# A four-layer graph-attention kernel: TensorE's round of layer 0 moves to the head of a loading beat, and slope and mask follow their spread one round sooner

## The chip, the cores and the metric

The kernel runs on one core of one Trainium2 chip, in one launch. The metric is the device time in microseconds. Three runs of the kernel before gave 914.55, 916.22 and 916.83 us; the median is 916.22 us. Times below that are counted "from the span's start" belong to one profiled execution.

## What is computed

There are 4096 nodes with 64 features, and a dense 0/1 adjacency matrix of 4096 x 4096 int32 (64 MB), very unevenly filled: the first rows have many neighbours and the last have few. Four graph-attention layers follow each other; each ends in a residual sum and a layer norm. Cut to what matters, one layer is:

```
Wh = x @ W
e  = (Wh @ a_src)[:, None] + (Wh @ a_dst)[None, :]
e  = leaky_relu(e)                       # slope 0.2 or 0.01
p  = softmax(where(adj > 0, e, -big), axis=1)
h  = p @ Wh                              # elu in layers 0, 2 and 3, a bias in layer 1
x  = layernorm(x + h)
```

## The kernel before, in words

**The sparse lists.** The matrix is read once, in 32 tiles of 128 rows (2 MB each). Of each tile the kernel makes, for each row, a list of its neighbours; after that all layers work on the lists alone. Lists are packed into 85 chunks of 128 slots. For each chunk GpSimd issues one indirect DMA (line 490) that gathers the rows of `table` (Wh and the two scores of each node) that the slots name, into `xg`.

**The loading beats.** While tiles are loaded, every engine goes through beats t = 0 to 34, in the same order. In beat t ScalarE makes the mask of tile t (`make_mask`, line 783, 4096 columns). TensorE packs it into code words (`pack`, 32 small products at line 567 behind one at 565, into one of two banks). VectorE takes the first eight words of every row (`first_round`, line 969). Tiles come in ten batches of one to four. For a batch b whose last tile is that of beat L, VectorE's `list_words` is in beat L (its `degb`, lines 1039 and 1042, is what TensorE's `first_slots`, line 578, waits for), `mark_slots` in L+1, `list_columns` in L+2, and in L+3 TensorE's `lists` (lines 599 and 600) and VectorE's `pick_neighbours`, which ends in `index` (line 1157) and so releases the gathers of that batch. `first_slots` lies in beats 0, 4, 8, 11, 15, 19, 23, 27, 29 and 31 (`TOP_AT`), `lists` in beats 7, 8, 11, 14, 18, 22, 26, 30, 32 and 34 (`PICK_AT`).

**Layer 0 runs inside the beats.** From beat 10 on, each engine also runs round i = t - 10 of layer 0. A round handles, for each stage of the pipeline, the segment (up to four chunks) that is i minus the stage's lag in order. The lags of layer 0 before the change are: spread 0, slope 1, mask 2, exp 4, turn 5, copy_turned 6, aggregate 6, combine and elu 7, center and rstd 8, scale 9, turn_x 10. What the stages are:

- `spread` (TensorE, lines 621 and 624) puts the gathered scores of a segment on all rows of a bank. There are two such banks: it waits until the segment two before it is masked.
- `slope` (ScalarE, line 795) writes the sloped score; `mask_scores` (VectorE, line 1172) joins both and takes the maximum (lines 1180 and 1181, once the last segment of a tile is there); `exponentials` (ScalarE, line 804) waits for that maximum.
- `turn` (TensorE, line 641) transposes, `copy_turned` (ScalarE, line 814) copies to SBUF, `aggregate` (TensorE, line 655) sums over neighbours. The first `aggregate` of a group of four tiles waits for `agg_read`, which `combine` of the group before it (VectorE, lines 1188 to 1204) gives. `combine` waits for the last `aggregate` of its own group.
- Then come the norm (lines 1215 to 1247) and the projection for the next layer (lines 520 to 537).

The 36 segments of layer 0 are, in order: eight of two chunks (tiles 20 to 27), three of four chunks (tile 0), 4 + 2 (tile 1), 4 + 1 (tile 2), five of four or three chunks and so on. Groups end at segments 3, 7, 15, 19, 23, 27, 31 and 35, so `combine` is in rounds 10, 14, 22 and so on, which are beats 20, 24 and 32.

**The order inside a beat** sets what waits for what, since every engine takes its instructions in order. TensorE: `pack(t)`, `lists`, the round, `first_slots`. ScalarE: `make_mask(t)`, then the round (copy_turned, slope, exp, rstd, elu). VectorE: the round (mask, combine, scale, center), then `first_round(t)`, `mark_slots`, `pick_neighbours`, `list_columns`, `list_words`. After beat 34, rounds 25 to 48 run without beats; after them come layers 1 to 3, whose rounds take a whole tile at a time.

Of the kernel before, what the change touches and what calls it, by code (L numbers as in the profile page):

```python
# [16 lines left out]
ALU = mybir.AluOpType  # L17
# [15 lines left out]
EPS = 1e-5  # L33
MASKED = -1e30
FLOOR = -1e20

BITS = 16
WORDS = N // BITS
# [55 lines left out]
GROUP = 4  # L94
# [44 lines left out]
def group_end(l, g):  # L139
# [8 lines left out]
WAIT_SEGS = max(SEGN) - 1  # L148
LAG = [{stage: lag + (WAIT_SEGS if l == 0 and stage not in ("spread", "slope", "mask") else 0)
        for stage, lag in LAG_TILE.items()} for l in range(LAYERS)]  # L150
ROUNDS = [len(STEPS[l]) + max(LAG[l].values()) for l in range(LAYERS)]
FIRST_TURN = 25


# [10 lines left out]

def segs(l, stage, i):

    p = i - LAG[l][stage]
    return STEPS[l][p] if 0 <= p < len(STEPS[l]) else ()


def group_of(l, stage, i):

    p = i - LAG[l][stage]
    if stage in ("turn_x", "copy_x", "project", "copy_wh", "own"):
        at = p + LAG[l]["turn_x"]
        return GROUP_ORDER[l][TURN_X_AT[l].index(at)] if at in TURN_X_AT[l] else None
    return GROUP_ORDER[l][GROUP_STEP[l].index(p)] if p in GROUP_STEP[l] else None


# [20 lines left out]
WIDE_AT = {2: 0, 3: 1, 4: 2}  # L201
PICK_AT = [[b for b in range(len(BATCHES)) if (LAST[b] + 3 if b else 8) == t] for t in range(BEATS)]
PICK_ORDER = [b for t in range(BEATS) for b in PICK_AT[t]]
ROUND_START = 10
OVER_ROUND = 30
SLOPE_BEAT = 7

# [1 line left out]
def rounds_at(t):  # L209

    return [t - ROUND_START] if t >= ROUND_START else []

# [17 lines left out]
def gat_kernel(nc, x_in, adj, adj_t, weights, bias, consts, out):  # L230
    with ExitStack() as ctx:
# [285 lines left out]
        def _(pe):  # L517
# [162 lines left out]

            done_rounds = 0
            for t in range(BEATS):
                if t < TILES:
                    pack(t)
                    if 1 <= t <= GROUPS // 2:
                        project_rows(2 * t - 2, 0)
                        project_rows(2 * t - 1, 0)
                    if t == 0:
                        pe.wait_ge(x_loaded, 16)
                    if t < GROUPS // 2:  # L690
                        turn_rows(2 * t, 2 * t, xt_copied, 2 * t)
                        turn_rows(2 * t + 1, 2 * t + 1, xt_copied, 2 * t)
                for b in PICK_AT[t]:
                    lists(b)
                if t == SLOPE_BEAT + 1:
                    sum_rows(0)
                for i in rounds_at(t):
                    run_round(0, i)
                    done_rounds = i + 1
                for b in TOP_AT[t]:  # L700
                    first_slots(b)
            for i in range(done_rounds, ROUNDS[0]):
# [193 lines left out]
        def _(v):  # L896
# [286 lines left out]
            def combine(l, g):  # L1183
# [11 lines left out]
                    link(t)  # L1195
                src = den[:, :] if several else seg_sum[:, SEG0[k0]:SEG0[k0] + GROUP]

                link(nc.vector.tensor_tensor(den[:, :], src, lonely[:, k0:k0 + GROUP], ALU.add))
                link(nc.vector.reciprocal(den[:, :], den[:, :]))
                for j in range(GROUP):  # L1200
                    t = nc.vector.scalar_tensor_tensor(  # L1201
# [256 lines left out]
```

## Time and profile before

| | |
|---|---|
| median of three runs | 916.22 us (914.55 to 916.83) |
| the profiled execution, its own time | 919.09 us |
| its span, first to last instruction | 917.0 us |
| loading, up to the end of beat 34 | 0 to about 296 us |
| rest of layer 0 | to about 336 us |
| layers 1, 2 and 3 | 336 to 917 us, each about 194 us on average, in which 85 gathers are issued 1.25 us apart |
| busy: TensorE, VectorE, ScalarE, GpSimd | 416.5, 409.7, 365.2, 322.4 us |
| mean granted TensorE clock | 0.728 |

How to read it: the shares of the whole span say little here, since the loading stretch and the layers have different limits. The stretch in question is 85 to 336 us, and there one has to follow each engine's order by hand: which instruction of a beat is late, and who stands behind it. In the rows, a number in brackets is the idle time of the engine before an instruction, and after the arrow stands what ended it; "remote" means that the profile found no instruction that did. "Issue" is idle time in which the engine waited for nothing that the profile shows.

### The profile page before, as it was taken

To read this page: it belongs to the slowest core of one execution; us is meant where nothing else is said; L and a number is where in the kernel's file an instruction comes from. 1 tells how busy PE (TensorE), PEld (TensorE's weight loads), DVE (VectorE), ACT (ScalarE), POOL (GpSimd) and SP (SyncE) were. 2 spreads that over 40 slices of the span, in tenths; PEclk is the share of its full clock that TensorE was granted. 3 is DMA by queue.
4 is the path that set the end of the run, shared out by engine and by line. 5 is a ranking of instruction groups with operands and counts; after the bars stand their busy time and mean duration, and the time that the engine had idled before them with its cause. 6 is when DMAs were issued, how large, how long until landed. Compare 5 with 4: busy or idle time off the path is not lost.

```text
span 917.0 us, 11117 instructions
## 1 busy us (share of the span) xinstructions
PE 416.5 (45%) x3558; PEld 366.7 (40%) x3558; DVE 409.7 (45%) x1867; ACT 365.2 (40%) x797; POOL 322.4 (35%) x344
## 2 busy tenths in 40 slices
PE   2543443446766842000398533101888241106984
PEld 1432332435665732000397523101887131005873
DVE  3884584676777840000158621000289300000787
ACT  2773563446773820000377510100488100102774
POOL 0005414324314037777000427775001467770000
PEclk9999999955656955555599756555699555555987
DMA  8999676557811111222000112221000112220000
GB/s 322 406 346 357 211 278 215 202 185 275 317 67 16 34 32 27 27 28 27 4 2 21 24 28 27 27 28 21 1 13 23 30 26 27 27 28 4 13 18 21
DMA packets 22085, 86.75 MB, mean 95 GB/s; under 512 B 6851, under 2 KB 12102, under 8 KB 17798
## 3 DMA queue, kind: packets, MB, share of 16 engines
q1 hardware_dynamic: 10102, 73.39, 20.8%
q0 software_dynamic: 10880, 11.51, 9.4%
q10 hardware_dynamic: 1040, 1.08, 0.3%
q8 instruction: 31, 0.51, 0.2%
q14 instruction: 32, 0.26, 0.1%
HBM read 80.58 MB, written 5.37 MB: 94 GB/s over the span
## 4 chain that ended last, share of the span: by engine, by line
another core or an unknown queue 27%; DVE 14%; PE 13%; issue 9%; ACT 5%; DMA 1%; POOL 1%; ACTq 0%; DVEq 0%
PE bank L655 6%; PE bank L624 3%; DVE num L1201 3%; PE bank L641 2%; DVE arena L1172 2%; ACT arena L795 1%; DVE stats L1226 1%; ACT arena L804 1%; ACT arena L814 1%; DVE lone L1188 1%; DVE mean_var L1229 1%; PE bank L621 1%; PE bank L535 1%; POOL xg L490 1%
## 5 line engine op out<-in xcount | busy, mean ns | idle before, releaser
L490 POOL DMA_INDIRECT xg<-table,index x340 | 322.2, 948 | 504.1 <-DMA table<-wh 265.1
L1172 DVE CUSTOM_DVE_ANT_0 arena<-bank,arena 128x256 f32<-128x256 f32 (+3 forms) x108 | 53.8, 499 | 346.4 <-ACT arena L795 178.3
L795 ACT ACTIVATE arena<-bank,sloped_own 128x256 f32<-128x256 f32 (+3 forms) x108 | 57.9, 537 | 300.3 <-remote 188.8
L621 PE MATMUL bank<-off_row,wall 128*128 128x256 bf16 (+3 forms) x144 | 52.6, 365 | 194.6 <-issue 126.1
L624 PE MATMUL bank<-packed,xg 128*128 128x128 f32 x744 | 139.3, 332 | 2.2 <-issue 2.0
L624 PEld LDWEIGHTS bank<-packed,xg 128*128 128x128 f32 x744 | 130.5, 245 | 7.2 <-issue 4.1
L783 ACT ACTIVATE arena<-arena,half 128x4096 bf16<-128x4096 int32 x32 | 118.3, 3701 | 26.1 <-remote 13.3
L641 PE MATMUL bank<-packed,arena 128*128 128x128 f32 x279 | 56.7, 316 | 110.7 <-ACT arena L814 95.4
L655 PE MATMUL bank<-xg,arena 128*128 128x64 f32 x558 | 88.1, 301 | 33.7 <-ACT arena L814 30.8
L621 PEld LDWEIGHTS bank<-off_row,wall 128*128 128x128 bf16 x144 | 21.8, 151 | 196.6 <-issue 155.9
L655 PEld LDWEIGHTS bank<-xg,arena 128*128 128x128 f32 x558 | 81.2, 219 | 42.6 <-ACT arena L814 37.7
L641 PEld LDWEIGHTS bank<-packed,arena 128*128 128x128 f32 x279 | 39.3, 164 | 115.2 <-issue 100.7
L814 ACT COPY arena<-bank 128x256 f32<-128x256 f32 (+3 forms) x108 | 44.9, 423 | 46.7 <-remote 43.2
L804 ACT ACTIVATE arena<-arena,neg_max 128x256 f32<-128x256 f32 (+3 forms) x108 | 60.9, 565 | 2.9 <-DVE neg_max L1181 2.9
L567 PE MATMUL bank<-packer,arena 128*128 128x11 bf16 x1024 | 37.8, 173 | 32.7 <-issue 32.7
L567 PEld LDWEIGHTS bank<-packer,arena 128*128 128x128 bf16 x1024 | 32.8, 103 | 45.1 <-issue 45.1
L795 ACT ACTIVATE score<-bank,sloped_own 128x256 f32<-128x256 f32 (+3 forms) x36 | 19.3, 537 | 64.7 <-remote 36.9
L969 DVE MAX8 top<-bank 128x8 f32<-128x256 f32 (+1 forms) x33 | 13.8, 421 | 65.3 <-remote 46.5
L655 PE MATMUL bank<-xg,slots 128*128 128x64 f32 x186 | 34.7, 333 | 6.0 <-DVE num L1201 4.7
L655 PEld LDWEIGHTS bank<-xg,slots 128*128 128x128 f32 x186 | 33.4, 259 | 8.0 <-DVE num L1201 5.6
L535 PE MATMUL bank<-wx_pair,xt 128*128 128x132 f32 x128 | 29.1, 366 | 14.0 <-ACT wh L752 10.6
L535 PEld LDWEIGHTS bank<-wx_pair,xt 128*128 128x128 f32 x128 | 23.1, 254 | 17.5 <-issue 11.7
(137 smaller groups left out, 658.0 us busy)
## 6 DMA issues: line engine op xcount, KB each, us to landing
arena<-in_adj_t SPq DMA_DIRECT2D x32, 2048.0 KB
xg<-table,index POOLq DMA_INDIRECT x340
table<-wh SPq DMA_DIRECT2D x24, 132.0 KB, 1.7
table<-wh ACTq DMA_DIRECT2D x1, 1056.0 KB
x<-in_x SPq DMA_DIRECT2D x1, 1024.0 KB, 10.8
out_x<-x SPq DMA_DIRECT2D x8, 128.0 KB, 1.9
slot_row<-in_c_slot_row SPq DMA_DIRECT2D x1, 384.0 KB, 10.5
packed<-in_c_packed SPq DMA_DIRECT2D x1, 352.0 KB
```

Source lines behind the costliest of these rows:

```text
L490: pool.indirect_dma_start(out=xg[:, c, :], out_offset=None, in_=table[l][0:rows, :], in_offset=bass.IndirectOffsetOnAxis(ap=index[:, c:c + ...
L535: t = nc.tensor.matmul(dst[:, 2 * j * WX:2 * (j + 1) * WX], xt[:, n % 2, j * P:(j + 1) * P], wx_pair[:, l, :, :].rearrange("p a f -> p (a ...
L567: ins = nc.tensor.matmul(codes[:, c * w:(c + 1) * w], masks[:, t % 2, c * P:(c + 1) * P], packer[:, :], start=False, stop=(c == TILES - 1))
L621: nc.tensor.matmul(bank[:, 0:m * P], wall[:, :], off_row[:, at:at + m * P], start=True, stop=False)
L624: t = nc.tensor.matmul(bank[:, c * P:(c + 1) * P], tcol_wide(xg[:, c1 + c, TCOL:TCOL + 1]), ident[:, :], start=False, stop=(c == m - 1))
L641: t = nc.tensor.transpose(turned_ps[turned_bank(n)][:, c * P:(c + 1) * P], scores(l, n)[:, c * P:(c + 1) * P], ident[:, :])
L655: t = nc.tensor.matmul(agg[:, (k % GROUP) * F:(k % GROUP + 1) * F], slots(l, n)[:, c * P:(c + 1) * P], xg[:, FIRST[k] + c0 + c, 0:F], star ...
L783: nc.scalar.activation(masks[:, t % 2, :], arena[:, t % 3, :], ACT.Sign, bias=half[:, :]).then_inc(mask_made, 1)
L795: nc.scalar.activation(scores(l, n)[:, 0:m * P], score_ps[n % len(score_ps)][:, 0:m * P], ACT.Relu, bias=sloped_own[:, k:k + 1], scale=ALP ...
L804: nc.scalar.activation(s, s, ACT.Exp, bias=neg_max[:, k:k + 1], accum_out=seg_sum[:, q:q + 1]).then_inc(exped, 1)
L814: nc.scalar.copy(slots(l, n)[:, 0:m * P], turned_ps[turned_bank(n)][:, 0:m * P]).then_inc(turned_copied, 1)
L1172: nc.vector.tensor_tensor_reduce(out=y, in0=score_ps[n % len(score_ps)][:, 0:m * P], in1=y, scale=1.0, scalar=MASKED, op0=ALU.add, op1=ALU ...
```

## The change

TensorE's round moves from behind `lists` to the head of the beat, in front of `pack(t)`. For rounds 0 to 21 of layer 0 (`LOAD_ROUNDS` = 22, beats 10 to 31) other lags hold: slope 0 instead of 1, mask 1 instead of 2, copy_turned 5 instead of 6; the lags of all other stages up to scale come out as before (exp 4, turn 5, aggregate 6, combine 7, and so on). From round 22 on the old lags hold again, and a stage leaves out in round 22 what it did in round 21 already. The orders of ScalarE and VectorE inside a beat stay. In `combine` of all layers the sum of `den` and `lonely` (line 1198) becomes one that first raises `den` to at least 1e-30.

```
-LAG as before for all rounds
+LOAD_LAG = {"spread": 0, "slope": 0, "mask": 1, "exp": 2, "turn": 3, "copy_turned": 3, "aggregate": 4,
+            "combine": 5, "elu": 5, "center": 6, "rstd": 6, "scale": 7}
+LOAD_LAG = {stage: lag + (WAIT_SEGS if stage not in ("spread", "slope", "mask") else 0) for stage, lag in LOAD_LAG.items()}
+ROUND_START = 10
+LOAD_ROUNDS = TILES - ROUND_START
+def step_of(l, stage, i):
+    if l == 0 and i < LOAD_ROUNDS:
+        return i - LOAD_LAG[stage] if stage in LOAD_LAG else None
+    p = i - LAG[l][stage]
+    return None if l == 0 and stage in LOAD_LAG and p + LOAD_LAG[stage] < LOAD_ROUNDS else p

 (TensorE's beats)
             for t in range(BEATS):
+                for i in rounds_at(t):
+                    run_round(0, i)
+                    done_rounds = i + 1
                 if t < TILES:
                     pack(t)
...
                 if t == SLOPE_BEAT + 1:
                     sum_rows(0)
-                for i in rounds_at(t):
-                    run_round(0, i)
-                    done_rounds = i + 1
                 for b in TOP_AT[t]:
                     first_slots(b)

 (combine)
-                link(nc.vector.tensor_tensor(den[:, :], src, lonely[:, k0:k0 + GROUP], ALU.add))
+                link(nc.vector.scalar_tensor_tensor(out=den[:, :], in0=src, scalar=TINY, in1=lonely[:, k0:k0 + GROUP],
+                                                    op0=ALU.max, op1=ALU.add))
```

`WAIT_SEGS` is 2, `TILES` is 32 and `TINY` is 1e-30. `segs` and `group_of` now ask `step_of` for the segment of a round.

## Rows read from the trace of the kernel before

**Rows 1.** The page, part 1: busy time, share of span, instructions of each engine.
```profile
PE 416.5 (45%) x3558; PEld 366.7 (40%) x3558; DVE 409.7 (45%) x1867; ACT 365.2 (40%) x797; POOL 322.4 (35%) x344
```
**Rows 2.** Busy time by stretch, beats 9 to 33 (stretch, length, engines, clock, DMA share, GB/s).
```profile
85.00:295.00 210.00, 111.39 (x1309) 94.65 (x1310) 140.53 (x564) 110.85 (x117) 71.04 (x74) 0.78 0.58 203
```
**Rows 3.** Waits of VectorE, 85 to 340 us (waits for: us in total, times, longest).
```profile
DVE top L969 <- remote: 46.5, 8, 13.1
DVE top L969 <- PE bank L567: 8.5, 6, 4.3
```
**Rows 4.** Timeline of GpSimd, first and last gather of beat 22's batch (start, us, engine).
```profile
210.91 0.94 POOL L490 DMA_INDIRECT xg<-table,index  x1 [20.14 <-DVE index L1157]
...
222.72 0.94 POOL L490 DMA_INDIRECT xg<-table,index  x1 [0.30 <-issue]
```
**Rows 5.** Timeline of TensorE in the same stretch: pack(23), first_slots(23), pack(24).
```profile
212.11 1.02 PE L567 MATMUL bank<-packer,arena 128*128 128x11 bf16 x32
...
217.40 0.16 PE L578 MATMUL bank<-degb,before 128*128 128x4 bf16 x1 [0.49 <-DVE degb L1042]
...
217.76 0.56 PE L567 MATMUL bank<-packer,arena 128*128 128x11 bf16 x16
...
225.10 0.37 PE L567 MATMUL bank<-packer,arena 128*128 128x11 bf16 x8 [1.23 <-issue]
```
**Rows 6.** Timeline of VectorE in the same stretch: beats 23 and 24.
```profile
215.85 0.43 DVE L969 MAX8 top<-bank 128x8 f32<-128x256 f32 x1 [4.61 <-remote]
...
217.08 0.17 DVE L1042 CAST degb<-deg 128x4 bf16<-128x4 f32 x1 [0.19 <-DVE key L979]
...
222.25 0.43 DVE L1188 TENSOR_TENSOR lone<-sum_wh,lonely 128x256 f32<-128x256 f32 x1 [1.18 <-remote]
...
223.16 0.86 DVE L1201 SCALAR_TENSOR_TENSOR num<-bank,den,lone 128x64 f32<-128x64 f32 x4
...
225.51 0.43 DVE L969 MAX8 top<-bank 128x8 f32<-128x256 f32 x1 [1.03 <-PE bank L567]
```
**Rows 7.** Timeline of ScalarE: an exponential of tile 0 in beat 22.
```profile
207.24 0.72 ACT L804 ACTIVATE score<-score,neg_max 128x512 f32<-128x512 f32 x1 [2.53 <-DVE neg_max L1181]
```
**Rows 8.** Timeline of TensorE, 258 to 292 us: first_slots(29), rounds 20 and 21.
```profile
265.99 0.16 PE L578 MATMUL bank<-degb,before 128*128 128x2 bf16 x1 [3.79 <-DVE degb L1042]
...
268.82 1.09 PE L641 MATMUL bank<-packed,score 128*128 128x128 f32 x4
269.71 0.53 PE L655 MATMUL bank<-xg,slots 128*128 128x64 f32 x2
...
270.35 1.49 PE L624 MATMUL bank<-packed,xg 128*128 128x128 f32 x6
...
273.94 1.81 PE L655 MATMUL bank<-xg,slots 128*128 128x64 f32 x8
```
**Rows 9.** Timeline of VectorE, 258 to 292 us: first_round(30), first_round(31), combine in round 22.
```profile
267.58 0.43 DVE L969 MAX8 top<-bank 128x8 f32<-128x256 f32 x1 [0.20 <-PE bank L567]
...
275.77 0.43 DVE L969 MAX8 top<-bank 128x8 f32<-128x256 f32 x1 [3.85 <-remote]
...
282.86 0.42 DVE L1188 TENSOR_TENSOR lone<-sum_wh,lonely 128x256 f32<-128x256 f32 x1 [3.55 <-remote]
```
**Rows 10.** Timeline of TensorE, 108 to 118 us: pack(12), then spread of round 2.
```profile
109.25 1.02 PE L567 MATMUL bank<-packer,arena 128*128 128x11 bf16 x32
...
111.74 1.06 PE L624 MATMUL bank<-packed,xg 128*128 128x128 f32 x4
```
**Rows 11.** Timeline of VectorE and GpSimd, 108 to 118 us: first_round(12), first gather.
```profile
108.56 0.94 POOL L490 DMA_INDIRECT xg<-table,index  x1 [8.00 <-DVE index L1157]
...
112.79 0.43 DVE L969 MAX8 top<-bank 128x8 f32<-128x256 f32 x1 [1.18 <-remote]
```
**Rows 12.** Groups of instructions: the sum of line 1198 and one of the new form.
```profile
L1244 DVE SCALAR_TENSOR_TENSOR stat<-stat,rstd 128x4 f32<-128x4 f32 x32 | 5.2, 163 | 1.1
...
L1198 DVE TENSOR_TENSOR den<-seg_sum,lonely 128x4 f32<-128x4 f32 x28 | 4.6, 163 | 1.0
```

More of the change, by code:

```diff
@@ L35 @@
 FLOOR = -1e20
+TINY = 1e-30
 BITS = 16
@@ L166, in segs @@
 def segs(l, stage, i):
-    p = i - LAG[l][stage]
-    return STEPS[l][p] if 0 <= p < len(STEPS[l]) else ()
+    p = step_of(l, stage, i)
+    return STEPS[l][p] if p is not None and 0 <= p < len(STEPS[l]) else ()
 def group_of(l, stage, i):
-    p = i - LAG[l][stage]
     if stage in ("turn_x", "copy_x", "project", "copy_wh", "own"):
-        at = p + LAG[l]["turn_x"]
+        at = i - LAG[l][stage] + LAG[l]["turn_x"]
         return GROUP_ORDER[l][TURN_X_AT[l].index(at)] if at in TURN_X_AT[l] else None
+    p = step_of(l, stage, i)
     return GROUP_ORDER[l][GROUP_STEP[l].index(p)] if p in GROUP_STEP[l] else None
@@ L203 @@
 PICK_ORDER = [b for t in range(BEATS) for b in PICK_AT[t]]
-ROUND_START = 10
 OVER_ROUND = 30
```

## The prediction

> **What bounds the kernel now.** I read the page's totals first: no engine is busy for even half of the span [rows 1], so the time lies in waits. The stretches come next. The change acts on rounds 0 to 24 of layer 0, which lie between beat 10 and beat 34, about 85 to 296 us; there VectorE is busy 140.5 of 210 us and is the fullest engine [rows 2]. So the question in each beat is what VectorE waits for. Its waits say it: nearly all are in front of `first_round` (line 969), which needs `pack` of the same beat: 46.5 us in 8 waits put down to "remote" and 8.5 us in 6 put down to TensorE [rows 3].
>
> Most of the "remote" ones are TensorE too, seen through gathers. The batch of beat 22 shows it. Its ten gathers run from 210.9 to 223.7 us [rows 4]. `pack(23)` was sent by 213.1 us, but VectorE goes on only at 215.85. `pack(24)` begins at 217.8, gets 16 of its 32 products out in 0.56 us, and then creeps: the last eight go at 225.1, 1.4 us after the last gather ended, and VectorE goes on at 225.5 [rows 5, 6]. 74 gathers run in this stretch, nearly all in seven batches like it [rows 2]. I call one a burst. A `pack` sent within some 2 us of its start is told 2.5 to 3 us late; whatever comes later is told when the burst ends. A burst is a fixed price as long as TensorE has sent nearly everything by its end.
>
> So VectorE's path is its own work, plus bursts, plus those places at which `pack` is late outside a burst.
>
> **What the change moves.** Between `lists(t)` and `pack(t+1)` TensorE did round t-10; now it does round t-9. That is the same position, and slope (ScalarE in beat t+1) and mask (VectorE in beat t+2) keep their distance to it, since their lags fall by one too. In most beats the change is thus only a renaming: another segment, the same waits. Four things are really different.
>
> 1. In beats in which a batch ends (11, 15, 19, 23, 27, 29), `first_slots` used to stand behind the round; now the next round stands behind `first_slots`, and `pack(t+1)` behind both. `first_slots` waits for `degb`, which comes late in VectorE's beat.
> 2. `combine` finds its `aggregate` done one position sooner. But the first `aggregate` of the next group now stands in front of `pack(t)` and waits for the `combine` of VectorE's same beat. Queued behind it are that round's spread and `pack`, for which VectorE's `first_round` waits. That is so in beats 20 and 24.
> 3. An exponential of a tile with several segments finds its maximum one beat sooner.
> 4. Round 22 (beat 32) goes in front of `lists(8)`, round 24 in front of `lists(9)`.
>
> **Their costs, beat by beat.**
>
> *Beat 30, outside any burst.* `first_slots(29)` ran at 265.99, `pack(30)` straight behind it, and VectorE took it at 267.58 after only 0.20 us of idle time: no slack [rows 8, 9]. Now round 20 lies between: four transposes, two products of `aggregate` and seven of spread, from 268.82 to 271.84, 3.0 us [rows 8]. Cost 2.5 to 3.4 us, taken 2.9.
>
> *Beat 12.* `pack(12)` was sent by 110.3 us, 1.7 us after the burst's first gather, and told at 112.79 [rows 10, 11]. Now round 2, at least its 1.06 us of spread [rows 10], goes in front. The pack is sent some 2.9 us after the first gather, later than any that I have seen told before the burst's end. If it still is, 1.2 us; if it waits for the end (six gathers some 1.25 us apart from 108.56 [rows 11], so about 115.8, and 1.5 behind that), 117.3, 4.5 us. ScalarE adds a risk at beats 10 and 11: `slope(0)` now stands in front of `make_mask(11)`, and its spread is sent in the middle of the first burst. Range 1.0 to 5.0, taken 2.7. VectorE has no wait behind beat 12 until the burst of beat 14, so all of it stays.
>
> *Beats 16 and 28, in bursts.* In beat 24's case TensorE had sent half a `pack` before it crept [rows 5]. With a round in front instead, that room is filled by the round. But the old round was in that room too, ahead of `first_slots`, so what is left at the burst's end is the same within a few products. Lower end nothing; upper end what a round takes by itself, less what is hidden: 0.7 us in beat 16 (two-chunk segments) and 2.6 us in beat 28. Taken 0 and 0.7.
>
> *Beat 20.* Behind `first_slots(19)` TensorE waits for `combine` of beat 20. VectorE had over 4 us to spare before `pack(20)`, the longest of the waits put down to TensorE [rows 3], so most is hidden: 0 to 2.3 us, taken 0.5.
>
> *Beat 24.* `combine`'s last product ends at 224.0 [rows 6], and its wait of 1.18 us goes, so 222.9. Then eight products of `aggregate` (1.81 us in rows 8), a spread of one chunk, and `pack(24)` with 1.4 us: about 227 against 225.5. If `first_round(23)` comes sooner, since the exponential's 2.53 us of wait [rows 7] no longer delays `make_mask(23)`, up to all of that is saved. 0 to 2.4, taken 0.8.
>
> *Beats 31 to 34.* The gain: `combine` of round 22 waited 3.55 us [rows 9] for an `aggregate` that was sent inside a burst; now it is sent before it, and VectorE, which works without a pause from there to the end of beat 34, moves up by up to 3.6 us. What is late next is `lists(8)`, now behind round 22. Against it: `aggregate` in front of `pack(31)` grows from two products to eight, 0.53 to 1.81 us [rows 8], so `pack(31)` is told later than 275.77 [rows 9]. If it falls to the burst's end, some 8 us late, `combine` no longer pays and 5 us are lost. Range -3.6 to +5, taken -2.0.
>
> *Nothing.* Line 1198 costs 163 ns, and a scalar_tensor_tensor of the same 128x4 shape at line 1244 also 163 ns [rows 12], 32 times: 0, bounded by 0.5 us either way. No DMA is added or moved to another queue. The tile loads on SyncE wait for `make_mask`, which waits for the packs priced above; layers 1 to 3 and rounds 25 to 48 keep their order.
>
> **The sum**, against the profiled execution's own 919.09 us (span 917.0, 2.1 around it; 2.87 above the median of the runs): 2.7 + 0 + 0.5 + 0.8 + 0.7 + 2.9 - 2.0 = +5.6, so 924.7; against the median of 916.22 it is **921.8 us**.
>
> **A rule beside the trace.** TensorE sent 16 products of `pack(24)` freely and then one in about 0.7 us [rows 5]. The Trainium skill's page "TensorE: Matmul & The Clock Gate", section "Architectural detail: the array is 16× 32×32, not 1× 128×128", gives TensorE a queue of 64 instructions, which would be 32 products with their weight loads; the trace fits this. By that rule a round and half a pack can wait in the queue, and beats 16, 20, 24 and 28 cost near their lower ends: the sum would be about +4.
>
> **Rivals.**
>
> *Faster.* The waits that go are worth more than the order costs: 3.55 us of `combine` in round 22, and 1.18 in beat 24 [rows 6, 9], together 4.7 us, while `pack` in beats 12 and 30 loses nothing net. Then 911.5 us; with the 2.53 us of rows 7 at most 909. For it: all three stand in the trace. Against it: two of the three lie in the shadow of a burst, whose end decides anyway, and `first_round(30)` had 0.20 us of slack.
>
> *No change, or: it does not do what it says.* The round at the head of beat t+1 is the same position as behind `lists(t)`; all but beats 30 and 31 to 34 are in shadows: +2.9 - 3.6 = -0.7, 915.5 us.
>
> *Much slower.* One mechanism: a `pack` in front of a burst is sent too late to be told before it ends. It decides from some 3 us behind the first gather. Beat 12 then costs 4.5 instead of 2.7, and beat 31 +5 instead of -2: 5.6 + 1.8 + 7 = +14.4, 930.6 us. For it: both packs move towards that point. Against it: I know the point from few bursts.
>
> **How the numbers follow.** Forecast (slower by 3 to 10 us) 0.40, much slower 0.13, no change 0.22, faster 0.25. A measurement of this kernel can tell about 0.3%, 2.7 us, from no change. So faster 0.25, within 0.3% 0.22, slower 0.53. The likeliest case by itself spans 918.5 to 927. The range that leaves out no more than 2 in 10 takes in most of the faster case and the much slower one: 911 to 931.
>
> **What would show it.** Right: `first_round(30)` waits about 3 us for TensorE; `combine` of round 22 follows the mask without its 3.55 us; `first_round(12)` waits 2 to 5 us; TensorE idles in front of `aggregate` in beats 20 and 24 until line 1201 ends; the last gathers of layer 0 begin later by as much as the kernel is slower, and layers 1 to 3 keep their length. Wrong: if bursts themselves become shorter or longer, or a `pack` is told before the burst ends in spite of a late start; then the difference has another source than the order of the steps. A change in the layers behind 336 us would be outside this account altogether.

## The result, and the profile after

Ten runs of the changed kernel have a median of 922.64 us (919.08 to 932.31), against 914.64 us for ten runs of the kernel before: ratio 1.0106, 95% interval 1.0066 to 1.0145, slower by 6 to 13 us. Two of the ten, at 932.3 us, lie over 1.5% above the fastest run and are left out of the ratio. The forecast was 921.8 us, but from a median of 916.22: it stood for +5.6 us, where the two medians differ by 8.0 us and the ratio makes it 9.7. The direction is right; 2.4 us are missing from the sum by the medians, some 4 by the ratio.

The profiled execution of after took 922.91 us (span 920.9). The stretch of [rows 2] and the waits of [rows 3], of after:

```profile
85.00:295.00 210.00, 110.52 (x1241) 93.04 (x1239) 132.66 (x523) 108.85 (x109) 67.94 (x72) 0.96 0.58 200
```
```profile
DVE top L984 <- remote: 57.4, 9, 13.7
DVE top L984 <- PE bank L582: 14.9, 5, 5.8
```

Lines 490 to 1198 of before have numbers higher by 15 in after (969 is 984, 567 is 582, 1148 is 1163, 1188 is 1203), those behind by 16. VectorE does 8 us less work in these 210 us: it is behind. Its waits in front of `first_round` grew from 46.5 + 8.5 to 57.4 + 14.9 us; 6.3 us of that are one wait, in front of `first_round(10)` (13.72 us instead of 7.40), which is 7.44 us in a second profile of after and so does not belong to the change. VectorE's timeline of after, the places of [rows 6, 9, 11] and the two `index` chains of beats 32 and 34:

```profile
118.12 0.43 DVE L984 MAX8 top<-bank 128x8 f32<-128x256 f32 x1 [5.46 <-remote]
...
231.52 0.43 DVE L984 MAX8 top<-bank 128x8 f32<-128x256 f32 x1 [3.60 <-PE bank L582]
...
276.56 0.43 DVE L984 MAX8 top<-bank 128x8 f32<-128x256 f32 x1 [2.94 <-PE bank L582]
...
284.74 0.43 DVE L984 MAX8 top<-bank 128x8 f32<-128x256 f32 x1 [3.84 <-remote]
...
287.55 0.42 DVE L1203 TENSOR_TENSOR lone<-sum_wh,lonely 128x256 f32<-128x256 f32 x1
...
293.50 0.16 DVE L1163 TENSOR_TENSOR rank<-packed,bank 128x3 f32<-128x3 f32 x1 [0.77 <-PE bank L615]
...
301.50 0.16 DVE L1163 TENSOR_TENSOR rank<-packed,bank 128x3 f32<-128x3 f32 x1 [1.08 <-PE bank L615]
```

The reader is to see three things foretold: `first_round(12)` waits 5.46 us (1.18 before), `first_round(30)` 2.94 (0.20), and `combine` of round 22 (line 1203) none (3.55). The last two lines, TensorE's `lists` being waited for, were named in the prediction but not priced. TensorE's timeline of after shows the new order of beats 29 and 30, to be read beside [rows 8]:

```profile
272.23 0.16 PE L593 MATMUL bank<-degb,before 128*128 128x2 bf16 x1 [6.09 <-DVE degb L1057]
272.38 1.08 PE L656 MATMUL bank<-packed,score 128*128 128x128 f32 x4
273.26 0.52 PE L670 MATMUL bank<-xg,slots 128*128 128x64 f32 x2
...
273.90 1.49 PE L639 MATMUL bank<-packed,xg 128*128 128x128 f32 x6
275.32 0.32 PE L580 MATMUL bank<-fix,ones_b 3*128 3x352 bf16 x1
275.57 0.96 PE L582 MATMUL bank<-packer,arena 128*128 128x11 bf16 x32
```

`first_slots(29)` waits 6.09 us for `degb`, and round 20 stands between it and `pack(30)`: from 272.38 to 275.3, 2.9 us. In beat 24 `aggregate` waits for `combine`'s last product, as foretold, and `pack(24)` stands behind it:

```profile
227.52 1.97 PE L670 MATMUL bank<-xg,slots 128*128 128x64 f32 x8 [4.07 <-DVE num L1217]
...
230.47 1.02 PE L582 MATMUL bank<-packer,arena 128*128 128x11 bf16 x32
```

One execution is a thin base here, as experiments below show. So this table takes VectorE's path in stretches, each from the start of one `first_round` (or `combine`, line 1188 or 1203) to that of another: three executions of before (the one above, one more, and one with the new sum alone) and two of after (the one above and one more). All in us; the forecast has the prediction's terms at the stretches where they fall.

| stretch | before | after | mean difference | forecast |
|---|---|---|---|---|
| start to first_round(11) | 105.95, 106.21, 104.25 | 107.01, 106.80 | +1.4 | 0 |
| to first_round(12) | 6.84, 9.80, 9.76 | 11.11, 11.29 | +2.4 | +2.7 |
| to first_round(16) | 40.32, 40.40, 40.45 | 40.30, 40.58 | 0.0 | 0 |
| to first_round(20) | 39.87, 40.07, 40.11 | 39.89, 40.08 | 0.0 | +0.5 |
| to first_round(24) | 32.53, 34.33, 34.38 | 33.21, 33.34 | -0.5 | +0.8 |
| to first_round(29) | 34.43, 34.57, 34.76 | 34.66, 35.39 | +0.4 | +0.7 |
| to first_round(30) | 7.64, 7.62, 7.44 | 10.38, 10.58 | +2.9 | +2.9 |
| to combine of round 22 | 15.28, 15.47, 15.44 | 10.99, 15.26 | -2.3 | -2.0 |
| to combine of round 26 | 14.15, 14.14, 14.15 | 17.09, 17.09 | +2.9 | 0 |
| to combine of round 30 | 8.89, 8.90, 8.89 | 11.96, 11.89 | +3.0 | 0 |
| to the end | 611.1, 605.7, 607.0 | 604.3, 611.5 | 0.0 | 0 |
| span | 917.0, 917.2, 916.6 | 920.9, 933.9 | +10.4 | +5.6 |

### The profile page after: what moved, and what is told of

The parts are those of the page before. It is cut to its first block, busy times and chain, and to the rows that moved or that the text cites. A ratio compares the mean times of both kernels' runs of the same rounds, so it can differ in the third digit from the quotient of the medians.

```text
span 920.9 us, 11117 instructions
## 1 busy us (share of the span) xinstructions
PE 422.9 (46%) x3558; PEld 371.8 (40%) x3558; DVE 409.8 (44%) x1867; ACT 365.5 (40%) x797; POOL 322.6 (35%) x344
## 3 DMA queue, kind: packets, MB, share of 16 engines
q0 software_dynamic: 10880, 11.51, 9.4%
q10 hardware_dynamic: 1040, 1.08, 0.3%
## 4 chain that ended last, share of the span: by engine, by line
another core or an unknown queue 27%; PE 15%; DVE 13%; issue 8%; ACT 5%; DMA 1%; POOL 1%; ACTq 0%; DVEq 0%
PE bank L670 6%; PE bank L639 4%; DVE num L1217 3%; PE bank L656 2%; DVE arena L1187 2%; DVE stats L1242 1%; ACT arena L810 1%; ACT arena L819 1%; PE bank L636 1%; DVE lone L1203 1%; ACT arena L829 1%; DVE mean_var L1245 1%; POOL xg L505 1%; DVE res L1239 1%
## 5 line engine op out<-in xcount | busy, mean ns | idle before, releaser
L639 PEld LDWEIGHTS bank<-packed,xg 128*128 128x128 f32 x744 | 133.5, 250 | 9.1 <-issue 5.7
L670 PE MATMUL bank<-xg,arena 128*128 128x64 f32 x558 | 85.3, 294 | 33.3 <-ACT arena L829 24.8
L670 PEld LDWEIGHTS bank<-xg,arena 128*128 128x128 f32 x558 | 78.2, 211 | 41.6 <-ACT arena L829 31.6
L984 DVE MAX8 top<-bank 128x8 f32<-128x256 f32 (+1 forms) x33 | 13.8, 421 | 81.4 <-remote 57.4
L670 PE MATMUL bank<-xg,slots 128*128 128x64 f32 x186 | 39.5, 369 | 17.6 <-issue 9.3
L670 PEld LDWEIGHTS bank<-xg,slots 128*128 128x128 f32 x186 | 38.0, 291 | 20.8 <-issue 10.1
L582 PE MATMUL bank<-packer,arena 128*128 128x11 bf16 x1024 | 34.7, 173 | 13.0 <-issue 13.0
L582 PEld LDWEIGHTS bank<-packer,arena 128*128 128x128 bf16 x1024 | 30.7, 104 | 22.5 <-issue 22.4
L550 PEld LDWEIGHTS bank<-wx_pair,xt 128*128 128x128 f32 x128 | 23.6, 258 | 19.3 <-issue 11.2
## 6 DMA issues: line engine op xcount, KB each, us to landing
x<-in_x SPq DMA_DIRECT2D x1, 1024.0 KB, 10.4
```

The lines of the kernel that those rows point to most:

```text
L550: t = nc.tensor.matmul(dst[:, 2 * j * WX:2 * (j + 1) * WX], xt[:, n % 2, j * P:(j + 1) * P], wx_pair[:, l, :, :].rearrange("p a f -> p (a ...
L582: ins = nc.tensor.matmul(codes[:, c * w:(c + 1) * w], masks[:, t % 2, c * P:(c + 1) * P], packer[:, :], start=False, stop=(c == TILES - 1))
L639: t = nc.tensor.matmul(bank[:, c * P:(c + 1) * P], tcol_wide(xg[:, c1 + c, TCOL:TCOL + 1]), ident[:, :], start=False, stop=(c == m - 1))
L670: t = nc.tensor.matmul(agg[:, (k % GROUP) * F:(k % GROUP + 1) * F], slots(l, n)[:, c * P:(c + 1) * P], xg[:, FIRST[k] + c0 + c, 0:F], star ...
```

## The experiments

**Two more looks.** No edit.

> The kernel before, unchanged, for one more profile of it. It tells which differences between the two first profiles belong to the kernels and which to single executions. Theory: what the order of the steps does comes back the same: first_round(30) waits 0.2 us, combine of round 22 waits 3 to 4 us, pack(12) is told at most 4.3 us behind the first gather of its burst. What belongs to the execution may differ: the clock of 290 to 320 us, the length of the first burst (70 to 100 us), and the length of layers 1 to 3. If the theory holds, layers 1 to 3 (from the first gather of layer 1 to the end) differ here from the first profile of before by several us, as the 7 us between the first profiles of before and after did. Rival: the 7 us belong to the change (later start, other clock history); then this profile has the same length of layers 1 to 3 as the first one of before within 2 us.

> The changed kernel, unchanged, for one more profile of it. Theory: first_round(12) is again 4 to 4.5 us later in its beat than in before, first_round(30) waits about 3 us, combine of round 22 follows without a wait, and first_round(31) is told either about 4.2 us behind the first gather of its burst (as in the first profile) or at the burst's end, 8.5 us behind it (as in two experiments). Whether the last is a coin's fall is what this profile tells apart: if it is, the time of beat 31 differs by 4.3 us between executions of one kernel. The clock of 290 to 310 us was 0.50 in the first profile and made rounds 26 to 30 3.1 us longer; by the theory that is chance of the execution and need not come back; the rival, that the changed order puts the clock down there, has it at 0.5 to 0.6 again.

Before: 919.1 us, the first profile's time. After: 935.8 us, on another chip than the ten runs above and longer than any of them. The rest behind round 30 varies by 5 us among executions of one kernel and by 7 of another, and its mean is the same: the 7 us that the first profile of after had won back there are chance. The theory that `pack(12)` is told at most 4.3 us behind the first gather fell: in the second look at before it was told at +7.19 us though it was sent no later. This is VectorE, and TensorE's next `pack` in the same burst:

```profile
116.00 0.43 DVE L969 MAX8 top<-bank 128x8 f32<-128x256 f32 x1 [4.14 <-remote]
```
```profile
113.39 0.70 PE L567 MATMUL bank<-packer,arena 128*128 128x11 bf16 x20
114.56 0.24 PE L567 MATMUL bank<-packer,arena 128*128 128x11 bf16 x3 [0.47 <-issue]
115.28 0.17 PE L567 MATMUL bank<-packer,arena 128*128 128x11 bf16 x1 [0.49 <-issue]
115.98 0.25 PE L567 MATMUL bank<-packer,arena 128*128 128x11 bf16 x3 [0.53 <-issue]
116.71 0.17 PE L567 MATMUL bank<-packer,arena 128*128 128x11 bf16 x1 [0.47 <-issue]
```

The second look at after, VectorE, beats 30 to 34:

```profile
278.06 0.43 DVE L984 MAX8 top<-bank 128x8 f32<-128x256 f32 x1 [3.13 <-PE bank L582]
...
290.56 0.43 DVE L984 MAX8 top<-bank 128x8 f32<-128x256 f32 x1 [8.18 <-remote]
293.32 0.42 DVE L1203 TENSOR_TENSOR lone<-sum_wh,lonely 128x256 f32<-128x256 f32 x1
299.27 0.16 DVE L1163 TENSOR_TENSOR rank<-packed,bank 128x3 f32<-128x3 f32 x1 [1.70 <-PE bank L615]
...
307.26 0.16 DVE L1163 TENSOR_TENSOR rank<-packed,bank 128x3 f32<-128x3 f32 x1 [1.08 <-PE bank L615]
```

`first_round(31)` waits 8.18 us instead of 3.84, the other of the two outcomes, and the gain on `combine` of round 22 is gone (stretch of 15.26 instead of 10.99). The waits for `lists` are there again. Now the rival on the clock; the stretches between combines of rounds 22, 26 and 30 (stretch, length, busy TensorE, its weight loads, VectorE, ScalarE, GpSimd, granted clock, DMA share, GB/s), before:

```profile
282.86:297.01 14.15, 10.91 (x83) 10.58 (x84) 12.87 (x69) 7.37 (x21) 4.20 (x5) 0.68 0.07 10
297.01:305.90 8.89, 7.67 (x71) 7.41 (x70) 7.12 (x38) 7.58 (x26) 1.47 (x2) 1.00 0.16 41
```

and in the second look at after:

```profile
293.32:310.41 17.09, 14.39 (x80) 13.23 (x79) 13.04 (x69) 6.28 (x18) 4.19 (x5) 0.50 0.05 8
310.41:322.30 11.89, 11.49 (x72) 10.97 (x72) 7.21 (x39) 7.82 (x26) 1.47 (x2) 0.66 0.12 30
```

In the first stretch VectorE has the same work (13.0 and 12.9 us) and idles 4.05 us instead of 1.28: 2.8 of the 2.9 us, and 1.70 + 1.08 of it stand in the lines on `lists`. In the second it has 7.2 us of work in either, and TensorE, with the same 71 or 72 products, is busy 11.5 of 11.9 us where it was 7.7 of 8.9: it has become the bound, at a granted clock of 0.66 instead of 1.00. This came in both profiles of after, and less strongly (11.34 us, clock 0.70) in the kernel with beat 11 alone below: the rival rather than chance.

The clock also has a part in the first stretch. In front of `lists(9)` stand six products of `aggregate` and four of spread; at 0.50 they took 1.38 and 1.06 us here, at 0.98 to 1.00 they take 0.78 and 0.61. In the two kernels below that turn beat 29 round the order of rounds 22 to 24 is that of after, but the clock is back at about 300 us; there VectorE does not wait for `lists(9)`, and the stretch is 15.98 us. So of the 2.9 us, 1.8 go with the order and 1.1 with the clock.

**Next round ahead of `first_slots`.** The changed kernel with this added behind `lists`; the round is then left out at the head of the next beat.

```
+ROUND_AHEAD = (11, 15, 19, 23, 27, 29)     # ahead_11: (11,)   ahead_29: (29,)
...
+                if t in ROUND_AHEAD:
+                    for i in rounds_at(t + 1):
+                        run_round(0, i)
+                        done_rounds = i + 1
                 for b in TOP_AT[t]:
                     first_slots(b)
```

> The changed kernel, with one thing undone: in beats 11, 15, 19, 23, 27 and 29 TensorE's next round is issued ahead of first_slots instead of behind it. Theory (the order around first_slots is what costs): the 2.9 us that first_round(30) waits go to about 0, pack(12) is sent sooner and 2 to 4 us of the 5.5 us before first_round(12) go, and the 2.5 us won at combine of round 22 stay: 5 to 7 us less than the changed kernel, so 0.995 to 1.005 of the kernel before. Rival (the order is a bystander; the kernel is slower since slope(0) stands ahead of make_mask(11), and since TensorE's clock is low in the last rounds of layer 0): within 2 us of the changed kernel, about 1.01 of the kernel before.

> As the run with six beats, in beat 29 alone. Theory: first_round(30) loses its wait of 2.9 us and nothing takes its place, since no gathers run there: 2.5 to 3 us less than the changed kernel, about 1.007 of the kernel before. Rival (what first_round(30) gains is taken again by the gathers of beat 30, whose pack(31) is then told at their end): no change against the changed kernel, 1.01.

> As the run with six beats, in beat 11 alone. Theory: round 2 no longer stands ahead of pack(12) behind first_slots(11), but it was not alone in making pack(12) late: slope(0) also moved ahead of make_mask(11), so make_mask(12) and make_mask(13) begin later. Of the 4.3 us that first_round(12) waits longer, 1.5 to 3 us go; 1.007 to 1.009 of the kernel before. Rival (the masks alone are the cause): nothing goes, 1.01. Rival (round 2 alone): all 4.3 us go, 1.006.

Ratios to before: 1.0092 (1.0057 to 1.0127), 1.0113 (1.0078 to 1.0148) and 1.0076 (1.0051 to 1.0102). None is told apart from the 1.0106 of after by its time. By time the first two theories fell, since their 0.995 to 1.005 and 1.007 lie outside the intervals; that of beat 11 stands. The profiles show the single steps. VectorE with beat 29 alone (its line 990 is `first_round`, 1169 the first step behind `lists`):

```profile
279.05 0.43 DVE L990 MAX8 top<-bank 128x8 f32<-128x256 f32 x1 [0.17 <-PE bank L583]
291.52 0.43 DVE L990 MAX8 top<-bank 128x8 f32<-128x256 f32 x1 [8.15 <-remote]
...
300.22 0.16 DVE L1169 TENSOR_TENSOR rank<-packed,bank 128x3 f32<-128x3 f32 x1 [1.70 <-PE bank L616]
```

`first_round(30)` waits 0.17 us as in before: the 2.9 us are the order of `first_slots(29)` and round 20, as the prediction had them. But the pack of beat 31 is still told late. `lists(8)` is still waited for (1.70 us), `lists(9)` no longer. The stretch between the combines of rounds 26 and 30 is back at 8.9 us, and so is the clock:

```profile
290.00:300.00 10.00, 4.79 (x27) 4.34 (x28) 6.46 (x32) 0.89 (x2) 2.05 (x3) 0.50 0.09 10
300.00:310.00 10.00, 6.10 (x61) 5.51 (x59) 8.79 (x47) 5.28 (x16) 3.94 (x5) 0.98 0.10 13
```

With beat 11 alone `first_round(12)` comes 9.74 us behind `first_round(11)`, as in two of three profiles of before, against 11.2 in after: the order in beat 11 costs 1.5 us, and nothing else of beat 12's cost belongs to the change.

These steps don't add up to the times. Against after, beat 29 turned round took away 2.9, 3.0 and 1.1 us in its profile, so that its ratio should be near 1.003; with all six beats it should be near 1.001 (the 1.5 us of beat 12 included). Both intervals lie above that. Each kernel was profiled once, and the execution with six beats (921.16 us) is the fastest of its eleven, 6.5 us under their median. So the steps are shown for the executions profiled; what the other executions pay in their place is not shown.

**First round in beat 11.**

```
-ROUND_START = 10
+ROUND_START = 11
```

> The changed kernel with its first round in beat 11 instead of 10: round t-10 then lies again between lists(t) and pack(t+1), as in before, while first_slots stays ahead of it. Theory (the cost of beat 12 is the amount of work sent ahead of pack(12): 1.4 us of the 4.3 came from first_slots ahead of the round, the rest from one more round of spread): pack(12) is sent at most 2 us behind the first gather and first_round(12) is only 0 to 2 us later than in before. Beat 30 still costs about 3 us, and one more round lies behind beat 34, 3 us: +5 to +9 us against before in all, ratio 1.005 to 1.010. Rival (the cost of beat 12 comes from the burst itself and not from what is sent ahead of it): first_round(12) is still 4 us late, total +9 to +13 us, ratio 1.010 to 1.014.

(`LOAD_ROUNDS` falls to 21 with it.) 1.0205 (1.0141 to 1.0269), its middle above either expectation. In beat 12 the theory fell: with as few rounds ahead of `pack(12)` as in before, it was sent at +2.79 and taken at +8.61 us, as in after. It is not one more round of spread, it is `first_slots(11)` ahead of the round. The rest of the loss lies in beats 21 to 28 (from first_round(20) to first_round(28) 72.7 us, against 62.3 and 63.9 in the two executions of after), and its trace shows where: the combines now fall in beats 21 and 25, behind the bursts and not in them. TensorE's `aggregate` waits for `combine`'s last product, with the spread and `pack(21)` behind it, and VectorE waits for that pack. TensorE, then VectorE:

```profile
204.72 1.12 PE L670 MATMUL bank<-xg,slots 128*128 128x64 f32 x4 [5.31 <-DVE num L1217]
```
```profile
209.35 0.43 DVE L984 MAX8 top<-bank 128x8 f32<-128x256 f32 x1 [4.23 <-PE bank L582]
```

In beat 25 the wait is 3.59 us. After has no wait at all in front of `first_round(21)` and `(25)`. So this is what the prediction's second difference costs where no burst hides it: about 4 us each time.

**Each half alone.** Before, with TensorE's round at the head of the beat and the old lags:

```
             for t in range(BEATS):
+                for i in rounds_at(t):
+                    run_round(0, i)
+                    done_rounds = i + 1
                 if t < TILES:
...
-                for i in rounds_at(t):
-                    run_round(0, i)
-                    done_rounds = i + 1
                 for b in TOP_AT[t]:
```

> The kernel before with TensorE's round at the head of the beat, but the old lags of slope, mask and copy_turned. Theory (head of beat t+1 and end of beat t are one position, and it is the lags of slope and mask that make the change a renaming): spread(t-10) at the head now waits for the mask that VectorE makes at the head of the same beat, so pack(t) follows the mask by a spread and a pack, 3 to 4 us, in front of first_round(t), in about 20 beats of which some 12 are not under gathers: 30 to 50 us slower than the kernel before, 1.03 to 1.06. Rival (a round at the head is cheap by itself, since TensorE is busy for half of the time): within 5 us of the kernel before.

After, with the opposite edit, so that only the new lags remain:

> The changed kernel with TensorE's round back behind pack(t), lists and sum_rows, ahead of first_slots, as in before: only the new lags of slope, mask and copy_turned are left. Each round then comes one position earlier than in before on ScalarE and VectorE, against the same place on TensorE. Theory (position and lags are two halves of one renaming, and each alone costs): slope of a segment is on ScalarE in the beat whose spread TensorE sends only behind pack(t), so make_mask(t+1) stands behind that spread, pack(t+1) comes later, and first_round waits more in nearly every beat; 1.01 to 1.05 of before. Rival: ScalarE is over a beat ahead of what VectorE needs, so that this costs nothing, and the order of first_slots is as in before: ratio 0.995 to 1.003, which would make it the better half of the change.

1.0535 (1.0491 to 1.0579) and 1.0468 (1.0422 to 1.0515). Each half costs 43 to 49 us, both together 10: the prediction's "mostly a renaming" is shown. The waits are those that the theories named. With the order alone, TensorE's spread waits 42.4 us in 9 places for the mask (17.0 in 3 in before); with the lags alone, TensorE waits 114.1 us in 21 places for `make_mask` (8.9 in 5 in before). The waits of VectorE, 85 to 340 us, order alone and lags alone, and that of TensorE, lags alone:

```profile
DVE top L969 <- remote: 78.1, 9, 14.0
DVE top L969 <- PE bank L567: 36.3, 13, 4.2
```
```profile
DVE top L984 <- remote: 69.8, 7, 15.7
DVE top L984 <- PE bank L582: 31.1, 9, 6.2
```
```profile
PE bank L580 <- ACT arena L798: 114.1, 21, 19.7
```

**The new sum alone.** Before with line 1198 as in the change.

> The kernel before with the changed sum in combine alone (den raised to at least 1e-30 first, in the same instruction). Theory: 163 ns for either form, 32 times, so nothing: ratio 1.000 within what the runs can tell (0.998 to 1.003). Rival: the two operations in one instruction cost VectorE more for each of the 32 and the kernel up to 0.5 us; it can't be told from nothing by the times, but the mean duration of the line in the profile would be over 163 ns.

1.0014 (0.9989 to 1.0040). Its group of instructions, 162 ns against the 163 of [rows 12]:

```profile
L1198 DVE SCALAR_TENSOR_TENSOR den<-seg_sum,lonely 128x4 f32<-128x4 f32 x28 | 4.5, 162 | 1.0
```

**Plain copies in layer 0.** Before, with

```
-                    gather(0, TILES_OF_CHUNK[c][0], c)
+                    r = c % TILES * P
+                    pool.dma_start(xg[:, c, :], table[0][r:r + P, :]).then_inc(gathered[TILES_OF_CHUNK[c][0]], 16)
```

> The kernel before in which each gather of layer 0 is a plain copy of rows that lie one behind the other in the table (the same bytes, the lists left out of it), so that only the kind of transfer that GpSimd issues differs; its output is not the layer's. It is to tell what a burst does to VectorE's waits. Theory (a pack is told late in a burst because GpSimd's indirect gathers hold something up): the waits of first_round in the stretch from 85 to 295 us put down to 'remote' fall from 46.5 us to under 15, those in beats 12, 16, 20, 24 and 31 go, and layer 0 ends 15 to 30 us earlier. Rival (the wait is for the work itself: TensorE's round and the arena): the waits of first_round stay within 10 us of 46.5 in sum.

859.35 us in one run, 62 less than the median of before on that chip and twice what the theory had expected. "Remote" is gone from VectorE's waits in front of `first_round`, and of TensorE's waits in front of `pack` only those for masks are left. From 85 to 340 us, VectorE with plain copies:

```profile
DVE top L970 <- PE bank L568: 7.8, 6, 2.4
```

TensorE, 85 to 295 us, before:

```profile
PE bank L567 <- issue: 32.7, 37, 1.9
```

and with plain copies there is no such line; the longest are these:

```profile
PE bank L622 <- DVE seg_max L1173: 15.0, 4, 7.7
PE bank L566 <- ACT arena L784: 12.5, 10, 2.4
```

The packs of beats 19, 23 and 27, sent 2.62, 2.19 and 2.08 us behind the first copy of their batch, were taken 0.03 to 0.04 us after they were sent. So a burst's price comes from the indirect gathers; copies from the same engine, at the same places of the program, have none, with the same number of packets and bytes on GpSimd's queue in the whole kernel (10880, 11.51 MB). (A plain copy keeps GpSimd busy for 542 ns instead of 948; whether the length or the kind matters is open. The output of this kernel is not the layer's, and it was profiled once.)

**Pack sent before the burst.** Before, with

```
+PACK_AHEAD = (11,)                    # early_all: (11, 14, 18, 22, 26, 30)
...
                 if t < TILES:
-                    pack(t)
+                    if t - 1 not in PACK_AHEAD:
+                        pack(t)
...
                     sum_rows(0)
+                if t in PACK_AHEAD:
+                    pack(t + 1)
                 for i in rounds_at(t):
```

> The kernel before, in which TensorE sends pack(12) behind lists(11), ahead of round 1 and first_slots(11). In the profiles so far first_round(12) came 4.2 and 7.2 us behind the burst's first gather where its pack was sent 1.7 us behind it, 7.1 us at 1.7 (two other kernels) and 8.5 to 8.7 us at 2.8. Theory (what decides is how far TensorE had sent when the burst began): pack(12) is now sent within 0.5 us of the first gather, before or behind it, and first_round(12) has no idle time (1.18 and 4.14 us in the two profiles of before). Spread of round 1 is told later, with slack of a beat. Gain 1.2 to 4.1 us, ratio 0.995 to 0.999. Rival (the telling is late by the burst whatever was sent before it): first_round(12) still waits 1 to 4 us, ratio 1.000 within 0.002, or above, as the spread is late too.

> The kernel before, in which the pack of the beat in which a burst falls is sent behind lists, ahead of the round, in beats 11, 14, 18, 22, 26 and 30. Theory: first_round(12), (15), (19), (23), (27) and (31) together idle under 8 us instead of 22.6 us (1.18, 1.06, 6.82, 4.61, 5.12 and 3.85 in the first profile of before); but in beats 16, 20, 24 and 28 the burst's end decides, so that what was gained is given back there, and combine of round 22 waits for its aggregate till the burst's end: by the time the net is between -4 us (beat 12 alone) and 0, ratio 0.995 to 1.000. Rival: the round, now sent inside the burst in front of first_slots, is told later and comes to stand in front of the second pack; then beats 16, 20, 24 and 28 are later than in before and the ratio is 1.005 to 1.02.

0.9969 (0.9941 to 0.9998) and 0.9968 (0.9935 to 1.0001). With beat 11 alone, the pack, the gather and VectorE:

```profile
108.99 1.02 PE L568 MATMUL bank<-packer,arena 128*128 128x11 bf16 x32
```
```profile
110.48 0.94 POOL L491 DMA_INDIRECT xg<-table,index  x1 [13.23 <-DVE index L1161]
```
```profile
113.46 0.42 DVE L973 MAX8 top<-bank 128x8 f32<-128x256 f32 x1
```

No wait at all: first_round(11) to (12) is 5.58 us instead of 8.8 on average, 3.2 us, and the ratio makes the gain 2.9 us (0.2 to 5.4). This version is faster than both kernels, by little. (Its line 973 is `first_round`, 568 `pack`.) In all six beats, the packs sent before the first gather (15, 19, 27 and 31) were taken with no idle time, but `first_round` of 16, 20 and 28 then waits 14.39, 10.98 and 5.73 us: as the theory had it, the burst's end takes nearly all of it back. In that execution `pack(12)` and `pack(23)` were sent 2.63 and 2.21 us behind the first gather in spite of the edit (TensorE waited 3.48 and 4.60 us for their masks) and taken at +7.18 and +5.71; so the six waits sum to 9.5 us, not under 8.

## Why the prediction was right, and where it was not

**Right.** *Beat 30*: forecast +2.9, found +2.9 in both profiles of after, and undone by the one order that was blamed. *Beats 16, 20, 24, 28*: forecast 0, 0.5, 0.8 and 0.7; the four stretches give 0, 0, -0.5 and +0.4, each within what executions differ by (up to 1.85 us in that of beat 24). A round moved ahead of `first_slots` costs nothing that can be told inside a burst: the shadow holds. The rule of the Trainium skill (page "TensorE: Matmul & The Clock Gate", section "Architectural detail: the array is 16× 32×32, not 1× 128×128"), a queue of 64 instructions, put these beats at their lower ends, and their sum is there. That does not test the rule: by the estimate that the prediction took from it, some 32 products of the second pack could get through, where 16 [rows 5] and 20 (second look) came out before TensorE began to creep. *The sum in `combine`*: nothing. *Layers 1 to 3*: 0 on average, though a single pair of profiles had shown -7.

**Right by luck in its size.** *Beat 12*: +2.7 forecast, +2.4 on average. The steps are others than I thought. I had [rows 11] as before's time, 4.2 us behind the first gather; it is the lucky one, 7.2 is the usual one (two of three executions, and two other kernels). And the pack is later by 1.1 us for waiting behind `first_slots(11)` and its `degb`, not for one more round, as the kernel with the first round in beat 11 shows. That costs 1.5 us, and 4.3 against the lucky execution, which is the 4.5 us that the prediction had for a wait till the burst's end. Its rule for a burst, that a `pack` sent within some 2 us of the start is told 2.5 to 3 us late, does not hold: sent at +1.70 us it was told 5.5 us later in two of three executions of before. Nor does "whatever comes later is told when the burst ends" hold in beat 31, where packs were taken at +8.5 us while gathers ran until +9.7. The risk from `slope(0)` ahead of `make_mask(11)` lies within the +1.4 us up to first_round(11). Of these, 0.5 us belong to the change: from first_round(10) to first_round(11) VectorE takes 3.40 us in both profiles of after and 2.87 in all three of before, since a mask has moved one beat forward. The rest can't be told from chance: five profiles of kernels that are the same as before up to `pack(11)` have first_round(11) between 104.25 and 107.88 us.

**Right in its mechanism, a matter of chance in its size.** *Beats 31 to 34*: the gain on `combine` of round 22 (3.55 us of wait gone) and the danger for `pack(31)` were both named, with -2.0 as the sum. In one execution -4.4 came out, in the other -0.1, since `pack(31)` was sent 2.06 or 2.94 us behind the first gather and taken at +4.23 or +8.56. The mechanism of the "much slower" rival is thus real, in one of the two executions of after and in the three kernels that send the next round ahead of `first_slots`, though its price was less than the 7 us given: `combine` had been waiting for the same burst's end anyway.

**Wrong.** The step "what is late next is `lists(8)`, now behind round 22" was left without a price, and "rounds 25 to 48 keep their order" was taken to mean that they keep their time. In beat 32 TensorE's `aggregate` of round 22 first waits for that beat's `combine` (1.59 us in the second look at after); the prediction had this wait for beats 20 and 24 only. Then `aggregate` (1.97 us) and spread (1.49 us) stand in front of `lists(8)`, and those of round 24 in front of `lists(9)`. VectorE goes through these beats without a pause in before, so what it waits there, 1.70 + 1.08 us, is paid in full: +2.9, of which 1.8 go with the order and 1.1 with the low clock. Rounds 26 to 30 are longer by 3.0 us, since TensorE's clock comes back later; for the clock the sum had no term at all. In the profiles this is most of what is missing: 5.9 us more than forecast behind `combine` of round 22, +1.4 us in front of beat 11, and -2.7 us in the rest. It is not shown to be what all executions pay, since the kernels that undo these steps are not told apart from after by their times.

That the absolute time came out within 1 us of the forecast is chance: the forecast started from 916.22 us, the median of three runs, and ten runs of the same kernel have 914.64; and the medians happen to differ by less than the ratio says.

## What to carry to other kernels

Where an engine's order is written by hand, moving a step and its lags together is nearly a renaming, and what is left is decided at a few places: those where the engine at the bound has no slack, and those where the order against a third step (here `first_slots` and `lists`) turns round. Price each of these, also the ones at the end of a stretch where the bound engine runs without pause. A wait that a burst hides for nothing cost about 4 us a time when the start moved by one beat and it came to lie outside. In front of a burst of indirect gathers, send what others wait for first: a product sent before the first gather was taken at once, one sent by 1.7 us behind it was taken 2.5 to 5.5 us after it was sent. And where a wait depends on such a burst, one profile is one throw: take two or three before a difference of a few microseconds is read as the change's, and hold the steps that the profile shows against the times of a kernel that undoes them.

## What the runs showed of the hardware

**What TensorE has sent is told late while indirect gathers are issued, and in steps.** The last product of `pack(12)` or `pack(31)` against the first gather, and when VectorE took it (it was waiting in all rows but the first; us behind the first gather):

| pack | sent by | taken at |
|---|---|---|
| 12, 31 (pack ahead) | -0.47, -1.21 | no idle time |
| 12 (before; again; new sum; two of `ahead`) | +1.71; +1.70 four times | 4.23; 7.19, 7.15, 7.14, 7.13 |
| 12 (after, again, ahead_29, start_11) | +2.83, 2.84, 2.83, 2.79 | 8.51, 8.69, 8.65, 8.61 |
| 31 (before; again; new sum; early_11; start_11) | +1.66; 1.44; 1.65; 1.66; 1.54 | 4.23; 5.02; 5.70; 5.70; 5.75 |
| 31 (after; again; ahead_29, _11, _all) | +2.06; 2.94; 2.94, 2.61, 2.94 | 4.23; 8.56; 8.53, 8.58, 7.09 |

All but one (5.02) lie near 4.2, 5.7, 7.1 or 8.6 us, steps of 1.4 to 1.5 us; the gathers are 1.25 us apart. In the same stretches TensorE often gets out only one to four products every 0.7 us with "issue" in front, 32.7 us in sum from 85 to 295 us. Both go with plain copies. What holds them is not shown. The Trainium skill's page "Runtime: NRT & Kernel Launch", section "Instruction fetch mechanics", says that an engine's sequencer fetches its instructions over a DMA queue of its own and that this is mostly hidden. The trace of before agrees for the burst of [rows 4]: from 211 to 223 us TensorE paused five times in `pack(24)`, for 0.5 to 1.1 us each, and the queues of the kernel's data are the only ones with packets, so that these pauses are not such fetches. The queues (packets, MB, share of 16 engines):

```profile
q1 hardware_dynamic: 215, 3.23, 67.7%
q0 software_dynamic: 173, 0.19, 16.4%
```

**TensorE's clock came back later in some kernels than in others.** In the first profile of before the granted clock is 0.50 (1.2 GHz) at 280 to 290 us, 0.91 at 290 to 300 and 1.00 (2.4 GHz) behind; in its other two it is 1.00 from 300 us on as well. In both profiles of after it is 0.50 up to 310 us, though TensorE is busy 9.25 of 10 us from 290 on in the first:

```profile
290.00:300.00 10.00, 9.25 (x51) 8.92 (x51) 7.54 (x41) 4.05 (x12) 3.01 (x4) 0.50 0.12 14
300.00:310.00 10.00, 9.25 (x50) 8.35 (x51) 7.60 (x40) 4.61 (x14) 2.83 (x3) 0.50 0.08 12
```

With beat 11 alone turned round it is 0.67 and 0.64 between 300 and 320 us. In the kernel with beat 29 turned round it is 0.98 from 300 to 310, and in the one with all six 1.00. The one with beat 29 differs from after by the place of one round alone. But the kernel whose rounds start in beat 11 keeps the order of after in beat 29, and its rounds 26 to 30 take 8.89 us as in before: what decides is open. The low clock was worth 3.0 us in rounds 26 to 30 in each profile of after, and 1.1 us ahead of them.
